# A graph network kernel: node rows kept as three bf16 parts, a gather ring of four groups, ScalarE tables loaded by hand

## What was changed

Every node row is split into three bf16 numbers whose sum is the float32 value: high, middle and low part. The tables in HBM hold 192 words a row (high, middle, low: 768 bytes) instead of 128; `hr` holds the high and middle part of each row, and the low parts lie in tables of their own (`h_lo`, `x1_lo`), from which ScalarE's queue loads them slice by slice. A float32 product with node rows becomes three bf16 products that accumulate in PSUM. The gather ring has four groups. In layernorm ScalarE rounds the high part, and GpSimd makes the other two with three operations a step; in layer 0's chunks VectorE makes all three, and ScalarE's queue stores three tensors for one. ScalarE's function tables are loaded by hand, once for Sqrt and once for Sigmoid, and the dummy Sigmoid at the head of each chunk is gone.

```diff
+RR = 4
+ROW = 192
...
-        rows = sb("rows", [P, RING, TILES, H])
+        rows = sb("rows", [P, RR, TILES, ROW])
...
-        a_blk = sb("a_blk", [QUART, HS, VC])
+        a_blk = sb("a_blk", [QUART, HS, VC], BF16)
+        lo_sl = sb("lo_sl", [QUART, HS, H], BF16)
+        lo_rows = sb("lo_rows", [QUART, NQ, H], BF16)
...
                     for i in range(LN_STEPS):
-                        sp.wait_ge(ln_relu, i + 1)
+                        k = i % 3
+                        sp.wait_ge(ln_lo, i + 1)
                         for a, b in PARTS:
                             sp.dma_start(by_node(h_table)[a:b, i * LN_C:(i + 1) * LN_C, :],
-                                         hr_chunks(i * LN_C, (i + 1) * LN_C)[a:b]).then_inc(h_stored, 16)
+                                         split[k].rearrange("p (c q) w -> p c (q w)", q=NQ)[a:b]).then_inc(h_stored[k], 16)
+                        sp.dma_start(hr[:, i * LN_T:(i + 1) * LN_T, :], split[k][:, :, 0:H]).then_inc(h_stored[k], 16)
+                        sp.dma_start(words(h_lo, i * LN_T, LN_T).rearrange("p (t w) -> p t w", w=H // 2),
+                                     split[k][:, :, H:ROW]).then_inc(h_stored[k], 16)
...
+            for i in range(LN_STEPS):
+                part, h_now = split_part[i % 3], hr[:, i * LN_T:(i + 1) * LN_T, :]
+                pool.wait_ge(ln_hi, i + 1)
+                nc.gpsimd.tensor_tensor(h_now, h_now, part[:, :, 0, :], ALU.subtract).then_inc(ln_rest, 1)
+                pool.wait_ge(ln_rest, i + 1)
+                nc.gpsimd.tensor_copy(part[:, :, 1, :], h_now).then_inc(ln_mid, 1)
+                pool.wait_ge(ln_mid, i + 1)
+                nc.gpsimd.tensor_tensor(part[:, :, 2, :], h_now, part[:, :, 1, :], ALU.subtract).then_inc(ln_lo, 1)
...
-                    if gi >= RING:
-                        return place_in(layer, gi - RING)
-                    return place_in(layer, gi - RING + SLOTS) - len(order(layer))
+                    if gi >= RR:
+                        return place_in(layer, gi - RR)
+                    return place_in(layer, gi - RR + SLOTS) - len(order(layer))
...
-            pe.wait_ge(ln_relu, LN_STEPS)
+            for k in range(3):
+                pe.wait_ge(h_stored[k], STORED[k])
...
-                    mm = nc.tensor.matmul(ps_v[0:VC, 0:H], a_blk[:, t - slice_at[sl], :], hr[:, t, :],
-                                          start=(t == 0), stop=(t == NT - 1))
+                    at = t - slice_at[sl]
+                    for k, part in enumerate((hr_part[:, t, 0, :], hr_part[:, t, 1, :], lo_sl[:, at, :])):
+                        mm = nc.tensor.matmul(ps_v[0:VC, 0:H], a_blk[:, at, :], part,
+                                              start=(t == 0 and k == 0), stop=(t == NT - 1 and k == 2))
+                return mm
+
+            def row_sums(to, rr, parts, hot):
+
+                for j in range(TILES):
+                    for k in range(3):
+                        mm = nc.tensor.matmul(to, row_part[0:parts, rr, j, k, :], hot[0:parts, j, :, 1],
+                                              start=(j == 0 and k == 0), stop=(j == TILES - 1 and k == 2))
                 return mm
...
+                def split_nodes(cc):
+
+                    dve.wait_ge(h_turned, cc)
+                    dve.wait_ge(chunk_done, cc)
+                    nc.vector.tensor_copy(x1_part[:, :, 0, :], ps_t_rows)
+                    dve.drain()
+                    nc.vector.tensor_tensor(ps_t_rows, ps_t_rows, x1_part[:, :, 0, :], ALU.subtract)
+                    dve.drain()
+                    nc.vector.tensor_copy(x1_part[:, :, 1, :], ps_t_rows)
+                    dve.drain()
+                    nc.vector.tensor_tensor(x1_part[:, :, 2, :], ps_t_rows, x1_part[:, :, 1, :],
+                                            ALU.subtract).then_inc(out_ready, 1)
...
+            act.preload_act_table(ACT.Sqrt)
...
+                    act.wait_ge(ln_relu, c + 1)
+                    if c >= 3:
+                        act.wait_ge(h_stored[c % 3], 16 * 4 * (c // 3))
+                    nc.scalar.copy(split_part[c % 3][:, :, 0, :], hr[:, c * LN_T:(c + 1) * LN_T, :]).then_inc(ln_hi, 1)
+
+            act.preload_act_table(ACT.Sigmoid)
...
+                    if k == 1:
+                        for ins in load_lo(act, (h_lo, x1_lo)[layer], sl):
+                            ins.then_inc(lo_loaded, 16)
...
+                def parts_out(i):
+
+                    t = chunk_at(i - 1) * NQ
+                    act.dma_start(x1_pair[:, bass.ds(t * H, NQ * H)].rearrange("p (q w) -> p q w", w=H),
+                                  x1_sb[:, :, 0:H]).then_inc(out_stored, 16)
+                    act.dma_start(x1_lo[:, bass.ds(t * (H // 2), NQ * H // 2)].rearrange("p (q w) -> p q w", w=H // 2),
+                                  x1_sb[:, :, H:ROW]).then_inc(out_stored, 16)
...
-                    nc.scalar.activation(scratch[:, :], zero[:, :], ACT.Sigmoid)
+                    with act.If(i > 1):
+                        nodes_stored()
```

More of the change, by code:

```diff
@@ L225, in build @@
         CLEAR_LATE = room[0]
-        ln_room = rows[0:QUART, :, :, :].rearrange("p r j f -> p (r j f)")
+        ln_room = rows[0:QUART, :, :, :].rearrange("p r j w -> p (r j w)")
         bn = ln_room[:, 0:NT * 6].rearrange("p (t s) -> p t s", s=6)
@@ L232, in build @@
         shift = ln_room[:, NT * 10:NT * 11]
+        LN_W = LN_T * ROW
+        assert NT * 11 + 2 * LN_W <= RR * TILES * ROW and 3 * LN_T <= HS
+        split = [ln_room[:, NT * 11 + k * LN_W:NT * 11 + (k + 1) * LN_W] for k in range(2)]
+        split.append(lo_sl[:, 0:3 * LN_T, :].rearrange("p t f -> p (t f)").bitcast(F32))
+        split = [a.rearrange("p (t w) -> p t w", w=ROW) for a in split]
+        split_part = [a.bitcast(BF16).rearrange("p t (s f) -> p t s f", s=3) for a in split]
         def bank(name):
@@ L253, in build @@
         attr_loaded = [sem(f"attr_loaded{s}") for s in range(RING)]
-        rows_loaded = [sem(f"rows_loaded{s}") for s in range(RING)]
+        rows_loaded = [sem(f"rows_loaded{s}") for s in range(RR)]
+        lo_loaded = sem("lo_loaded")
+        lo_rows_loaded = sem("lo_rows_loaded")
+        again_lo = sem("again_lo")
         hr_loaded = [sem(f"hr_loaded{k}") for k in range(SUBS)]
@@ L282, in build @@
         ln_relu = sem("ln_relu")
-        h_stored = sem("h_stored")
+        ln_hi = sem("ln_hi")
+        ln_rest = sem("ln_rest")
+        ln_mid = sem("ln_mid")
+        ln_lo = sem("ln_lo")
+        h_stored = [sem(f"h_stored{k}") for k in range(3)]
         agg_zeroed = sem("agg_zeroed")
@@ L369, in gather_use @@
         def gather_use(layer, it, gi):
-            return it * SUBS + gi // RING + layer * (STEPS + (gi % RING == 0))
+            return it * (SLOTS // RR) + gi // RR + layer * (ITERS * (SLOTS // RR) + (gi % RR == 0))
         def idx_use(layer, it, gi):
@@ L466, in row_pairs, with words, load_lo @@
             return a.rearrange("p q f -> p (q f)")
+        def words(t, first, n):
+            return t[:, bass.ds(first * (H // 2), n * (H // 2))]
+        def load_lo(eng, table, sl):
+            n = slice_at[sl + 1] - slice_at[sl]
+            to = lo_sl[:, 0:n, :].rearrange("p t f -> p (t f)").bitcast(F32)
+            return [eng.dma_start(to[a:b], words(table, slice_at[sl], n)[a:b]) for a, b in PARTS]
+        STORED = [16 * 4 * len(range(k, LN_STEPS, 3)) for k in range(3)]
         def tiles_of(r):
@@ L573, in _ @@
                         load_group(layer, 0, q, gi, ai)
[L574 removed]
+                    sp.wait_ge(out_stored, 48 * CHUNKS)
                     for k in range(SUBS):
[L576 removed]
+                        first, last = (slice_at[min(2 * i, SLICES)] for i in (k, k + 1))
                         for a, b in PARTS:
[L578 to L579 removed]
+                            sp.dma_start(hr[:, first:last, :].rearrange("p t f -> p (t f)")[a:b],
+                                         x1_pair[a:b, first * H:last * H]).then_inc(hr_loaded[k], 16)
                 with sp.Fori(0, ITERS) as it:
@@ L687, in _ @@
                         pool.sem_inc(gather_issued, 1)
-                        gather(r, i, P)
+                        gather(gi % RR, r, i, P)
                 pool.wait_ge(group_summed, layer * ORDERED[0] + place(layer, ITERS, rows_free(0)) + 1 + AHEAD)
@@ L691, in _ @@
                 pool.sem_inc(gather_issued, 1)
-                gather(0, 0, REST)
+                gather(0, 0, 0, REST)
                 def over_gather(g, parts, sent, n, done):
@@ L778, in over_group @@
                         pe.wait_ge(x_onehot_ready, count)
-                        for j in range(TILES):
-                            nc.tensor.matmul(ps_win[0][:, XAT:XAT + XWIN], rows[0:parts, 0, j, :],
-                                             onehot_x[0:parts, j, :], start=(j == 0), stop=(j == TILES - 1))
+                        row_sums(ps_win[0][:, XAT:XAT + XWIN], 0, parts, onehot_x_part)
                         for j in range(TILES):
```

(60 more changed lines are left out.)

62 lines of the change are left out of this document (38 added, 24 removed).

## The computation

```python
h = jnp.maximum(_layernorm(x, axis=-1), 0.0)
...
msg = jnp.concatenate([x[src], edge_attr], axis=-1) @ W_msg.T
agg = jax.ops.segment_sum(msg, dst, num_segments=n_nodes)
return _gru_cell(agg, x, Wih, Whh, bih, bhh)          # twice, with other weights
...
x = x + _L0_gnn_ref(h, edge_index, edge_attr_64, ...)
```

## Baseline

| what | us |
|---|---|
| median of 3 runs | 3232.23 (3228.47 to 3234.52) |
| profiled execution, its own time | 3235.79 |
| its span in the trace | 3234.1 |
| TensorE matmul busy | 2458.4 (76%) |
| GpSimd busy | 2333.1 (72%) |
| VectorE busy | 1528.1 (47%) |
| ScalarE busy | 991.0 (31%) |
| first gather of layer 0 starts at | 72.51 |
| GpSimd idle between the layers' gathers | 56.53 |

### Its profile

How to read it: one execution, slowest core, us unless ns; L and a number is a source line. 1 busy time by engine, 2 the same in 40 slices (tenths; PEclk the granted TensorE clock), 3 DMA queues, 4 the chain that set the end, 5 groups by cost and what they waited for, 6 DMA issues and landing times.

```text
span 3234.1 us, 74397 instructions
## 1 busy us (share of the span) xinstructions
PE 2458.4 (76%) x20375; PEld 2178.4 (67%) x20376; DVE 1528.1 (47%) x4895; ACT 991.0 (31%) x2344; POOL 2333.1 (72%) x2390
## 2 busy tenths in 40 slices
PE   0778879888888888898856667667767777777787
PEld 0667768777787777787736566657766666676675
DVE  5645545554454555554523344443434444444444
ACT  5212223222233333343332222223223233233333
POOL 4577777777777777777627777777777777777772
PEclk9979888888798898898977777777778787787888
DMA  7233333333333333333343222222222222222221
GB/s 197 70 84 90 89 89 91 90 90 89 87 94 88 93 92 88 90 96 84 83 96 66 53 58 55 58 58 58 61 55 61 59 62 62 61 61 60 63 61 41
DMA packets 350922, 249.44 MB, mean 77 GB/s; under 512 B 226506, under 2 KB 312334, under 8 KB 350628
## 3 DMA queue, kind: packets, MB, share of 16 engines
q0 software_dynamic: 75232, 155.02, 19.0%
q1 hardware_dynamic: 254617, 70.47, 10.4%
q10 hardware_dynamic: 20779, 20.48, 2.1%
HBM read 226.51 MB, written 19.20 MB: 76 GB/s over the span
## 4 chain that ended last, share of the span: by engine, by line
POOL 48%; issue 19%; PE 19%; DVE 4%; DMA 3%; DVEq 2%; ACT 2%; POOLq 1%; SPq 1%; ACTq 1%
POOL rows L670 48%; PE ps_v L766 5%; PE ps_win L806 4%; PE ps_win L790 3%; ACT hr L1374 1%; DVEq L1192 1%; PE ps_b L884 1%; DMA rows<-x_table,idx 1%; PE ps_d L870 1%; PE ps_b L883 1%; PE ps_d L899 1%; DMA hr<-in_x_dram 1%; DMA rows<-h_table,idx 1%; SPq L578 1%; DVEq L1222 1%
## 5 line engine op out<-in xcount | busy, mean ns | idle before, releaser
L670 POOL DMA_INDIRECT rows<-h_table,idx x1156 | 1152.9, 997 | 431.3 <-issue 394.9
L670 POOL DMA_INDIRECT rows<-x_table,idx x1156 | 1152.9, 997 | 410.6 <-issue 402.5
L806 PE MATMUL ps_win<-onehot,rows 128*128 128x80 f32 x4624 | 757.2, 316 | 378.8 <-DMA rows<-x_table,idx 274.6
L806 PEld LDWEIGHTS ps_win<-onehot,rows 128*128 128x128 f32 x4624 | 674.4, 224 | 438.4 <-issue 228.3
L766 PE MATMUL ps_v<-hr,a_blk 125*128 125x128 f32 x4800 | 714.7, 319 | 0.0
L766 PEld LDWEIGHTS ps_v<-hr,a_blk 125*128 125x128 f32 x4800 | 698.2, 235 | 0.0
L1120 DVE SCALAR_TENSOR_TENSOR v_hot<-v_cur,lane 128x42 bf16<-128x42 f32 (+13 forms) x1180 | 435.3, 424 | 197.7 <-PE ps_q L759 190.0
L1396 ACT COPY a_blk<-ps_q 125x224 f32<-125x224 f32 (+5 forms) x504 | 223.5, 480 | 767.5 <-PE ps_q L759 703.0
L790 PE MATMUL ps_win<-onehot,attr 128*64 128x80 f32 x3128 | 316.1, 255 | 122.5 <-DVE onehot L1135 82.5
L790 PEld LDWEIGHTS ps_win<-onehot,attr 128*64 128x64 f32 x3128 | 261.9, 150 | 166.0 <-DVE onehot L1135 87.1
L1135 DVE TENSOR_TENSOR onehot<-lane,rel 128x320 f32<-128x320 f32 x682 | 338.5, 496 | 23.4
(11 more groups left out here) (193 smaller groups left out, 2007.7 us busy)
## 6 DMA issues: line engine op xcount, KB each, us to landing
attr<-in_edge_attr_dram SPq DMA_DIRECT2D x390, 128.0 KB
rows<-h_table,idx POOLq DMA_INDIRECT x1156
rows<-x_table,idx POOLq DMA_INDIRECT x1156
dst_in<-in_dst_dram SPq DMA_DIRECT2D x678, 2.0 KB
idx<-in_src_dram SPq DMA_DIRECT2D x576, 2.0 KB
x_table<-out_sb ACTq DMA_DIRECT2D x50, 125.0 KB
attr<-in_x_dram ACTq DMA_DIRECT2D x50, 125.0 KB
out_dram<-out_sb ACTq DMA_DIRECT2D x50, 125.0 KB
```

The lines of the kernel that those rows point to most:

```text
L670: nc.gpsimd.indirect_dma_start(out=rows[0:parts, s, j, :], out_offset=None, in_=table[:, :], in_offset=bass.IndirectOffsetOnAxis(ap=idx[0: ...
L806: mm = nc.tensor.matmul(ps_win[r % 2][:, 0:WIN], rows[0:parts, rr, j, :], onehot[0:parts, r % 2, j, :], start=(j == 0), stop=(j == TILES - 1))
```

## Timing with the edit

New time over old: 1.1043, so slower.

The changed kernel takes 3568.52 us (median of 4 runs, 3562.92 to 3570.74) against 3230.35 us for the kernel before: a ratio of 1.1043, 95% interval 1.1024 to 1.1062. That is slower, as forecast, but by 338 us where 40 were forecast, and outside the range. The profiled span grew from 3234.1 to 3569.0 us, by 334.9 us.

The account below looks back on a forecast made before the run. GpSimd's serial gathers were taken as the bound; prologue +40 us, storing three forms +8 and new ring waits +8, against -16 of gains, on 3230.35 us, gave 3272 us, range 3222 to 3308.

Parts of the forecast that it names:

- GpSimd's gathers bound the kernel: Both layers: GpSimd issues 1156 gathers a layer at some 1.30 us each, about 1500 us a layer, number and cost unchanged.
- Lighter products on TensorE: Row and node products in three bf16 passes: with a few microseconds of table loads, only 10 to 20 us to gain.
- Layernorm with the split: Before the first gather: 25 steps of an estimated 2.6 to 3.2 us, 22 to 37 us more; whole prologue +40 us.
- The shorter ring: Gather ring of four: no gathers ahead of TensorE's first group, 10 us at the start; new waits later, +8 us.
- Storing three forms: Between the layers: storing the rows' three forms was put at +8 us.
- GpSimd lost only 18.8 us waiting for TensorE: Whole run before: GpSimd's 18.8 us of waits for row products, taken as nearly all that lighter TensorE work could gain.

## Afterwards

### Why the prediction was wrong: right in direction, three costs far too small

The forecast was 3272 us (3222 to 3308), slower with a chance of 0.72. The time was 3568.52 us. The main cause is that the change made two short serial pieces of the kernel much longer, at places where everything else waits for them: the GRU chunks, which follow each other in layer 0 at 11.3 us instead of 7.0, and the layernorm steps ahead of the first gather, at 6.2 us instead of 1.72. With the low-part load and the stores of a chunk moved off its chain and VectorE's split of the new rows left out (all but its first operation), the changed kernel took 3451.18 us, 117 us less; with the prologue's two extra stores merely cut into 112 and 13 partitions, 3518.00 us, 51 us less. The direction came out for a reason that was only in part the forecast's: of the 334.9 us by which the profiled span grew, 201.1 came neither from the prologue nor from the shorter ring, and there the forecast had put 8 us.

Step by step:

- **GpSimd's gathers bound the kernel, and the change makes none cheaper or dearer: right for the cost, but not for the bound.** A gather took 1015 and 1005 ns after for 997 before, though its rows grew from 512 to 768 bytes. But after the change GpSimd has 17% of the chain of waits that ended last, for 48% before, and TensorE 28% for 19%.
- **Lighter products on TensorE bring little: not contradicted.** Row products fell from 757.2 to 434.6 us of busy time, and the gather stages still grew. No run has the lighter products alone, so what they bring was not measured.
- **Layernorm with the split: a step of 2.6 to 3.2 us, the prologue 40 us longer. Mis-sized.** The three GpSimd operations took 2.91 us and had been priced at 1.3 to 2.4: a subtraction took 2.25 ns an element, above the 1.55 ns of a VectorE operation that served as the upper bound. Not priced at all was that the next rounding waits until a buffer's stores have landed. A step took 6.2 us and the first gather came at 198.5 us for 72.5. The kernel before with a ring of four alone starts at 105.2 us; with the stores cut as 112 and 13 partitions the changed kernel starts at 147.1 us. So of the 126 us, taken in this order, 33 belong to the ring (the kernel before has issued only eight gathers by then and waits), 42 to the split and what it still waits for, about the 40 us forecast for the whole prologue, and 51 to two DMAs over 125 partitions. In the stretch of the layernorm steps the stores' queue moved the same bytes at a DMA share of 49.3%, and of 77.8% with the cut; while the uncut ones ran by themselves the share was 0.34. Long pieces in those stores, uncut, gave back 29 us. The step that failed is that four stores for two were named and put at nothing, though each of the three buffers that take turns is free only when its stores have landed.
- **The shorter ring: 10 us at the start and 8 us of new waits. Too small.** Alone, in the kernel before, it cost 43 us (3276.52 us).
- **Storing three forms: 8 us, between the layers only. Wrong in kind.** The forecast looked at chunks only where gathers had ended. But each chunk holds TensorE inside the gather stages too, and no group is summed meanwhile. Beyond the short ring's own 40.5 us and the prologue's further 93.3 us, the span grew by 201.1 us: 118.1 in layer 0's gathers, 41.9 in layer 1's, 30.0 between the layers and 11.1 at the end (sum 334.9). Moving the load and the stores off the chunk's chain gave back 69.3 of the 201.1 us, and leaving out the split 55.5 more.
- **"GpSimd lost only 18.8 us waiting for TensorE", read as slack. The reading that failed.** A small wait limits what a faster TensorE can bring; it does not say how much longer TensorE may be held. Making only the chunk of the kernel before about 2 us longer, by having ScalarE wait in mid-chunk until the chunk's store had landed, cost 112 us (3342.45 us), with float32 products, 512-byte rows and six groups in the ring. A likely reason, not tested, is that there was little room to catch up: in layer 0 TensorE was busy 1298.67 of 1540.40 us.

An explanation that fell as well: that long chunks cost only because the ring is short. Alone they cost 112 us and the ring 43; together 160, which is hardly more than the sum. The rows' ring was not the only limit on running ahead: with six groups and long chunks GpSimd waited 52.3 us for indices, loaded in order behind edges that need one of four places.

What stays open: 76.3 of the 201.1 us. With the chunks at 7.4 us, layer 0's gathers still took 1588.0 us, 51.5 more than with the short ring alone, and about 25 us are left in the pause, layer 1 and the end. Two differences in layer 0 could make the 51.5 us. On the chain of waits a gather lands 3.8 us after its issue, for 2.8 us in the kernel before with a ring of four (medians), and TensorE waits 187.7 us for gathered rows, for 118.8. TensorE also waits 30.0 us for the slices of low parts, which the kernel before does not load. No run isolates either. The granted clock is no reason for that rest: its mean was 0.86 there and 0.87 with the short ring alone. In the changed kernel it was 0.82 (0.87 before), and the products of edge attributes, which the change leaves as they are, took 336.8 us instead of 316.1; so a part of its loss may go with the clock, which no run holds fixed. Nor was a ring of six tried in the changed kernel, where four places of 768-byte rows take as many bytes as six of 512.

The Trainium skill, page "DMA: Bandwidth & Descriptors", section "Why a DMA increments its semaphore by 16 and not by 1", says that a DMA from such a queue runs on the largest number of engines, up to 16, that divides the outermost dimension of its source and of its destination, here the partitions; for 125 that is 5, for 112 it is 16. The trace agrees: the DMA share was 0.34 while the DMAs over 125 partitions ran, where 5 of 16 would be 0.31, and 1.00 while the table's stores, cut at 112, ran.

### What to carry to other kernels

A small wait of the bounding engine on another engine caps what speeding that other engine up can bring; it is no allowance for holding it longer. Price every piece of work that an engine does in one go between its steady work (here a chunk), and every buffer that is free only when a store has landed, by its whole chain: copy, split, issue, landing. When a store over a number of partitions like 125 is on such a chain, try it cut in two (here 112 and 13) and look at the DMA share while it runs; and issue loads and stores where nobody waits for them.

### What the runs showed of the hardware

- Two DMAs a step over 125 partitions made a step of 6.2 us, at a DMA share of 0.34 while they ran; cut into 112 and 13, with the same bytes and pieces, the step was 4.05 us.
- One small DMA in the chain of a chunk (low parts, 62.5 KB) was issued at 1403.22 us, and TensorE waited for it until 1408.09: 4.9 us, where whole chunks used to follow each other at 7.0.
- A gather's cost on GpSimd hardly depended on the row: 997 ns with 512 bytes, 1005 to 1015 ns with 768.
- A GpSimd subtraction of two float32 tiles of 512 elements took 1.15 us and a cast to bf16 0.61 us, where a memset ran at 0.84 ns an element. The Trainium skill, page "GPSIMD Engine Reference", section "Elementwise — side-by-side cycle accounting", gives about 2.6 cycles an element for an operation with two inputs; at the 1.2 GHz in its example that is an estimate of 1.11 us, and the trace agrees.
